# Type one-hots made only in the general path, type weights by shifts, edge operands split by chunks

## The chip, the cores and the metric

The kernel runs on one core of one Trainium2 chip. Its time is device microseconds of one execution of the whole program. The engines are TensorE (PE), VectorE (DVE), ScalarE (ACT), GpSimd (POOL) and SyncE (SP). Each has a program of its own, and they meet at semaphores and at the end of every block of the program.

## The reference, cut to what matters

A graph of 3125 nodes with 64 features and 103125 edges, sorted by target, goes through four graph layers, each followed by a layer norm. The change touches the tables made from the edge list, and the operands of the second layer, an edge convolution with a maximum over each node's edges:

```python
def _L1_gnn_ref(x, edge_index, W1, b1, W2, b2):
    row, col = (edge_index[0], edge_index[1])
    x_row = x[row]
    x_col = x[col]
    h = jnp.concatenate([x_row, x_col - x_row], axis=1)
    h = jax.nn.relu(h @ W1 + b1)
    h = h @ W2 + b2
    out = jax.ops.segment_max(h, row, num_segments=x.shape[0])
    out = jnp.where(jnp.isfinite(out), out, jnp.zeros_like(out))
    return out
```

The fourth layer is relational, with eight edge types: for each node and type a mean over the edges of that type, from counts

```python
comb = dst * num_rel + edge_type
cnt = jax.ops.segment_sum(jnp.ones(src.shape, dtype=x.dtype), comb, num_segments=num_nodes * num_rel)
```

## The kernel before

The program is a row of blocks, one after the other, with all engines meeting between two blocks. Nodes lie in W = 25 windows of 128; edges in 806 tiles of 128, padded to NT = 896, so that an edge table is a tile of 128 partitions and 896 columns.

**prepare** loads sources, targets and types of the edges as integers, makes floats of them, turns them on TensorE (L346) and keeps them as `src_t`, `dst_t` and `typ` (L284). From these VectorE makes `rowf` and `msg_row` (the row of each edge's message, L286 and L287), `src_i` (L288) and `type_hot`, eight one-hot columns for each edge in bf16 (L290). Only then, in its program's order, come the comparisons `hit` (L297, L303) with bounds that TensorE has spread (L357), and a chain of small steps to the table of windows, which SP stores (L237).

**span_tables** is a similar short block. **count_codes** packs, for each pair of nodes, the number of edges of every type into one 16-bit code: each edge is given the weight 4 to the power of its type, `edge[:, :, 2]`. Before, VectorE makes that weight as a sum over `type_hot` times 4**r (one TENSOR_SCALAR at L708 and seven SCALAR_TENSOR_TENSORs at L710). After it, the engines go into a loop of 25 turns (four spans of edges each). At a turn's head VectorE and TensorE load the first edge, the last and the place of four spans into registers (`load_row`, L451, three registers to a load) and ScalarE lays out the parameters of the next span (L781, L783). VectorE then makes one-hot tiles (L719, L721, L734, L736) for TensorE's products (L750). In the same block POOL fills the spare rows of `edge_runs` with ten stores of 1 MB (L697).

`type_hot` and `msg_row` have two other readers, count_edges and relation_sums, which stand under a condition, `when(k, 1)`: the general path, which runs where the codes don't hold the counts. In the profiled execution it isn't taken.

**edge_features** makes p = x (W1a - W1b) + b1 and q = x W1b, 128 wide for each node, by 13 products for pairs of windows (L1531). ScalarE copies p (L1541) and q (L1542) from PSUM, and the second copy raises `kept`. When all 13 are kept, SP stores q (L1440), and VectorE splits q, then p, into three bf16 parts each: cast, subtract, cast, subtract, cast, each over all 25 windows (L1508, L1510). When the three parts of q are made (`q_ok`), SP stores them (L1442), and the block ends when VectorE is through and the stores have landed. The next block, **edge_runs**, gathers rows of these parts for each edge with POOL and adds them on TensorE to products with the parts of p; it turns 220 times.

## Time and profile before

| | us |
|---|---|
| median of 3 runs | 5124.34 (5118.6 to 5125.5) |
| the profiled execution | 5122.0 |
| its span, first to last instruction | 5120.2 |
| PE busy | 3898.8 (76%) |
| DVE busy | 3000.6 (59%) |
| ACT busy | 1928.4 (38%) |
| POOL busy | 886.3 (17%) |

Shares of busy time over the whole span say little here, since each block has a limit of its own. The chain that ended last, on the page, reaches back only through the last layer norm, where a meeting of the engines cuts it. A block is read from its own stretch of the timeline: which instruction ends it, and what that one waited for.

### The profile page before, as it was taken

The page shows a single profiled execution, that of the slowest core. Times are in us where ns is not written, and L with a number is a line of the kernel's source. Part 1 is how long each engine was busy: PE and PEld are TensorE (multiplying, and loading weights), DVE is VectorE, ACT ScalarE, POOL GpSimd, SP SyncE. Part 2 cuts the span into 40 slices and gives each one's busy share as a digit, 9 for nine tenths or more (in the row PEclk, how much of TensorE's full clock was granted, in tenths as well). Part 3 has the DMA queues.
Part 4 walks back from the last instruction along what each step waited for, and adds up shares of the span by engine and source line. Part 5 has one row for each costly group of instructions (what it writes and reads, how often), then busy time and mean ns, then how long its engine had stood idle before and what let it go on. Part 6 is the DMA issues. An engine that isn't in the chain of part 4 may idle for free. (4 is left out here: it accounts for less than half of the span.)

```text
span 5120.2 us, 111920 instructions
## 1 busy us (share of the span) xinstructions
PE 3898.8 (76%) x33516; PEld 2678.1 (52%) x33731; DVE 3000.6 (59%) x6855; ACT 1928.4 (38%) x2458; POOL 886.3 (17%) x994
## 2 busy tenths in 40 slices
PE   2666667674677777776588888788888699979997
PEld 1222227673334434343344444444444599979997
DVE  6988886656333333333356555365555677767776
ACT  0111113300111111111265555455555565646664
POOL 1000000000677777776100000000000000000000
PEclk6888888896788899898599999799999899989998
DMA  2000007593566666665111111111111011111110
GB/s 100 32 32 32 32 32 267 215 248 101 126 145 144 145 144 145 145 144 117 37 65 51 52 63 51 40 52 61 54 51 64 28 45 38 45 34 39 45 38 26
DMA packets 385754, 425.73 MB, mean 83 GB/s; under 512 B 269055, under 2 KB 334710, under 8 KB 384390
## 3 DMA queue, kind: packets, MB, share of 16 engines
q1 hardware_dynamic: 221430, 277.46, 17.7%
q0 software_dynamic: 44480, 97.87, 8.1%
q10 hardware_dynamic: 119760, 49.33, 3.4%
q8 instruction: 46, 0.75, 0.1%
q14 instruction: 38, 0.31, 0.0%
HBM read 317.96 MB, written 106.12 MB: 83 GB/s over the span
## 5 line engine op out<-in xcount | busy, mean ns | idle before, releaser
L1648 POOL DMA_INDIRECT er_got<-edge_q_parts,er_now x880 | 833.6, 947 | 275.7 <-issue 259.5
L1795 DVE TENSOR_TENSOR_SCAN er_run<-er_cut,er_carry,er_out 64x512 f32 x220 | 279.8, 1272 | 444.6 <-PE er_back L1697 419.7
L750 PE MATMUL code_ps<-code_hot_l,code_hot_k 128*128 128x400 bf16 x1600 | 355.1, 363 | 222.4 <-DVE code_hot_l L721 216.6
L2692 PE MATMUL r1d_up<-r1d_xs,r1d_dig 128*128 128x193 bf16 x5000 | 435.8, 247 | 14.8 <-DVE r1d_dig L2630 14.8
L2692 PE MATMUL r0d_up<-r0d_xs,r0d_dig 128*128 128x193 bf16 x5000 | 435.6, 247 | 14.9 <-DVE r0d_dig L2630 14.9
L2692 PEld LDWEIGHTS r1d_up<-r1d_xs,r1d_dig 128*128 128x128 bf16 x5000 | 429.1, 98 | 15.7 <-issue 15.1
L2692 PEld LDWEIGHTS r0d_up<-r0d_xs,r0d_dig 128*128 128x128 bf16 x5000 | 428.9, 98 | 15.8 <-issue 15.2
L1679 PE MATMUL er_pre<-identb,er_got 128*128 128x128 bf16 x2640 | 357.4, 240 | 65.7 <-ACTq L1761 53.7
L1679 PEld LDWEIGHTS er_pre<-identb,er_got 128*128 (+1 forms) x2640 | 255.2, 104 | 238.7 <-issue 156.2
L750 PEld LDWEIGHTS code_ps<-code_hot_l,code_hot_k 128*128 128x128 bf16 x1600 | 149.2, 105 | 418.9 <-DVE code_hot_l L721 307.4
L2579 ACT ACTIVATE r1d_dig<-r1d_raw 128x3200 bf16<-128x3200 uint16 x100 | 281.4, 2862 | 199.9 <-DVE r1d_raw L2624 199.9
L2579 ACT ACTIVATE r0d_dig<-r0d_raw 128x3200 bf16<-128x3200 uint16 x100 | 281.5, 2862 | 199.7 <-DVE r0d_raw L2624 199.7
L2474 DVE CUSTOM_DVE_ANT_0 a1s_seen<-a1s_seen,a1s_rows 128x768 f32<-128x768 f32 x200 | 190.2, 988 | 270.4 <-ACT a1s_seen L2335 270.4
L2474 DVE CUSTOM_DVE_ANT_0 a0s_seen<-a0s_seen,a0s_rows 128x768 f32<-128x768 f32 x200 | 190.2, 988 | 269.0 <-ACT a0s_seen L2335 269.0
L1689 PE MATMUL er_out<-er_hid,er_w2s 128*64 (+1 forms) x440 | 272.2, 704 | 87.9 <-issue 84.8
L721 DVE TENSOR_SCALAR code_hot_l<-code_iota_l,code_low_of 128x800 bf16<-128x800 f16 x800 | 337.4, 422 | 0.0
L1734 ACT ACTIVATE er_hid<-er_pre 128x512 f32<-128x512 f32 x220 | 131.3, 597 | 454.2 <-PE er_pre L1679 424.4
L2342 ACT ACTIVATE a1s_ext<-a1s_t 128x512 f32<-128x512 f32 (+1 forms) x325 | 185.4, 578 | 291.1 <-PE a1s_t L2396 291.1
L2342 ACT ACTIVATE a0s_ext<-a0s_t 128x512 f32<-128x512 f32 (+1 forms) x325 | 185.4, 578 | 291.0 <-PE a0s_t L2396 291.0
L791 ACT ACTIVATE code_codes<-code_ps 128x800 f32 (+1 forms) x100 | 83.7, 837 | 540.7 <-PE code_ps L750 540.7
L719 DVE TENSOR_SCALAR code_hot_k<-code_iota_k,code_key_of 128x128 bf16<-128x128 bf16 x800 | 247.0, 309 | 66.4 <-PE code_ps L750 52.7
L2407 PE MATMUL a1s_o<-a1s_ext,va 128*64 128x128 f32 x2500 | 233.6, 311 | 64.3 <-ACT a1s_ext L2342 64.2
(402 smaller groups left out, 6437.4 us busy)
## 6 DMA issues: line engine op xcount, KB each, us to landing
er_line<-target_line SPq DMA_DIRECT2D x220, 128.0 KB
edge_runs<-er_rows ACTq DMA_DIRECT2D x220, 128.0 KB
pair_codes<-code_codes SPq DMA_DIRECT2D x25, 800.0 KB, 3.3
c0s_code<-pair_codes SPq DMA_DIRECT2D x25, 800.0 KB, 8.0
count_panels<-c0s_panel SPq DMA_DIRECT2D x25, 800.0 KB, 5.3
count_rows<-c0s_rows ACTq DMA_DIRECT2D x25, 800.0 KB, 6.3
c1s_cols<-count_panels SPq DMA_DIRECT2D x25, 800.0 KB, 5.9
c1s_rows<-count_rows SPq DMA_DIRECT2D x25, 800.0 KB, 7.3
```

What stands on the lines that cost most here:

```text
L719: v.tensor_scalar(hot_k[:, j, :], iota_k[:, :], key_of[u][:, j, 0:1], key_of[u][:, j, 1:2], ALU.is_equal, ALU.mult)
L721: last = v.tensor_scalar(hot_l[:, j, :], iota_l[:, :], low_of[u][:, j, 0:1], None, ALU.is_equal)
L750: last = pe.matmul(ps[u][:, c * CUT:c * CUT + HALF], keys, lows[:, c * HALF:(c + 1) * HALF], start=fresh, stop=True, skip_group_check=True)
L1648: pool.indirect_dma_start(out=got[:, i, j, :], out_offset=None, in_=k.q_parts[:, :], in_offset=bass.IndirectOffsetOnAxis(ap=now[:, i * G + ...
L1679: last = pe.matmul(pre[:, ds(half, 1), j * P:(j + 1) * P].rearrange("p a e -> p (a e)"), got[:, ds(slot, 1), j, part * H:(part + 1) * H] . ...
L1689: pe.matmul(out[:, ds(half, 1), :].rearrange("p a e -> p (a e)"), w2s[:, :], hid[:, ds(half, 1), :].rearrange("p a e -> p (a e)"), start=T ...
L1795: v.tensor_tensor_scan(run[:, :], cut[:, ds((g + (CUTS - back_)) % CUTS, 1), :] .rearrange("p a e -> p (a e)"), out[:, ds((g + back_) % 2, ...
L2342: act.activation(ext[(u + j) % 2][:, 0:2 * n * P], tps[slot(j)][:, 0:2 * n * P], ACT.Copy).then_inc(lined, 1)
L2407: last = pe.matmul(ops[u][h * D:(h + 1) * D, 0:P], k.va[:, b + i, h * D:(h + 1) * D], ext[(u + j) % 2][:, (2 * i + h) * P:(2 * i + h + 1) ...
L2474: last = v.tensor_tensor_reduce(seen[u][:, h, a:b], seen[u][:, h, a:b], rows[u][:, a:b], 1.0, 0.0, ALU.mult, ALU.add, den[u][:, h, c:c + 1])
L2579: act.activation(dig[r][:, :, :].rearrange("p s d -> p (s d)"), raw[2 * half + i // 2][:, :], ACT.Copy).then_inc(whole_a, 1)
L2692: last = pe.matmul(up[:, b, t * DST:(t + 1) * DST], dig[r][:, c, :], xs[:, c, 0:DST], start=(c == 0), stop=(c == W - 1), skip_group_check= ...
```

## The change

In **prepare**, `rowf`, `msg_row` and `type_hot` are no longer made. `typ` stays on chip as `k.typ`, and count_edges makes the three at its head, inside its condition. In **count_codes** the weight is made from integers: a tile of ones, `typ` cast to integers, shifted left by one (two times the type), the ones shifted left by that, and the result cast to `edge[:, :, 2]`. In **edge_features** ScalarE makes the first bf16 part of p and of q itself, from PSUM, with two more copies for each pair; VectorE makes the other two parts by four chunks of 8, 8, 6 and 3 windows, each as soon as its pairs are kept, p and q side by side with a `rest` of their own; SP stores the parts of q chunk by chunk.

```diff
@@ prepare
-            own.do(v.scalar_tensor_tensor(rowf[:, :], typ[:, :], float(NP), k.src_t[:, :], ALU.mult, ALU.add))
-            own.did(v.tensor_copy(k.msg_row[:, :], rowf[:, :]))
             own.did(v.tensor_copy(k.src_i[:, :], k.src_t[:, :]))
-            for r in range(NREL):
-                own.did(v.tensor_scalar(k.type_hot[:, :, r], typ[:, :], float(r), None, ALU.is_equal))
@@ count_edges, under its condition
+                own.do(v.scalar_tensor_tensor(rowf[:, :], k.typ[:, :], float(NP), k.src_t[:, :], ALU.mult, ALU.add))
+                own.did(v.tensor_copy(k.msg_row[:, :], rowf[:, :]))
+                for r in range(NREL):
+                    own.did(v.tensor_scalar(k.type_hot[:, :, r], k.typ[:, :], float(r), None, ALU.is_equal))
@@ count_codes
-            own.do(v.tensor_scalar(edge[:, :, 2], k.type_hot[:, :, 0], 1.0, None, ALU.mult))
-            for r in range(1, NREL):
-                own.do(v.scalar_tensor_tensor(edge[:, :, 2], k.type_hot[:, :, r], float(4 ** r), edge[:, :, 2],
-                                              ALU.mult, ALU.add))
+            own.did(v.memset(one_i[:, :], 1))
+            own.do(v.tensor_copy(bits_i[:, :], k.typ[:, :]))
+            own.do(v.tensor_scalar(bits_i[:, :], bits_i[:, :], 1, None, ALU.logical_shift_left))
+            own.do(v.tensor_tensor(bits_i[:, :], one_i[:, :], bits_i[:, :], ALU.logical_shift_left))
+            own.do(v.tensor_copy(edge[:, :, 2], bits_i[:, :]))
@@ edge_features
+        CHUNKS = [(0, 8), (8, 16), (16, 22), (22, W)]
...
-            sp.wait_ge(q_ok, 1)
-            sp.dma_start(k.q_parts.rearrange("(w p) h -> p w h", p=P),
-                         q_parts[:, :, :, :].rearrange("p w a h -> p w (a h)")).then_inc(stored, 16)
-            sp.wait_ge(stored, 96)
+            for n, (a, b) in enumerate(CHUNKS):
+                sp.wait_ge(q_ok, n + 1)
+                sp.dma_start(k.q_parts.rearrange("(w p) h -> p w h", p=P)[:, a:b, :],
+                             q_parts[:, a:b, :, :].rearrange("p w a h -> p w (a h)")).then_inc(stored, 16)
+            sp.wait_ge(stored, 80 + 16 * len(CHUNKS))
...
-            v.wait_ge(kept, len(PAIRS))
-            for whole_, parts in ((qs, q_parts), (k.p, k.p_parts)):
-                left = whole_
-                for part in range(3):
-                    own.do(v.tensor_copy(parts[:, :, part, :], left[:, :, :]))
-                    if part < 2:
-                        own.do(v.tensor_tensor(rest[:, :, :], left[:, :, :], parts[:, :, part, :], ALU.subtract))
-                        left = rest
-                if whole_ is qs:
-                    v.sem_inc(q_ok, 1)
+            for a, b in CHUNKS:
+                v.wait_ge(kept, (b + 1) // 2)
+                both = ((qs, q_parts, rest[0][:, 0:b - a, :]), (k.p, k.p_parts, rest[1][:, 0:b - a, :]))
+                for whole_, parts, left in both:
+                    own.did(v.tensor_tensor(left, whole_[:, a:b, :], parts[:, a:b, 0, :], ALU.subtract))
+                own.wait()
+                for whole_, parts, left in both:
+                    own.did(v.tensor_copy(parts[:, a:b, 1, :], left))
+                own.wait()
+                for whole_, parts, left in both:
+                    own.did(v.tensor_tensor(parts[:, a:b, 2, :], left, parts[:, a:b, 1, :], ALU.subtract))
+                own.wait()
+                v.sem_inc(q_ok, 1)
...
                 act.activation(k.p[:, w:w + m, :], both[:, :, 0, :], ACT.Copy)
+                act.activation(k.p_parts[:, w:w + m, 0, :], both[:, :, 0, :], ACT.Copy)
+                act.activation(q_parts[:, w:w + m, 0, :], both[:, :, 1, :], ACT.Copy)
                 act.activation(qs[:, w:w + m, :], both[:, :, 1, :], ACT.Copy).then_inc(kept, 1)
```

VectorE in prepare, before, from the copy of `typ` to the first `hit`:

```order
L284 COPY typ<-tp 128x896
L286 SCALAR_TENSOR_TENSOR rowf<-typ,src_t 128x896
L287 CAST msg_row<-rowf 128x896
L288 CAST src_i<-src_t 128x896
L290 TENSOR_SCALAR type_hot<-typ 128x896 x8
L297 TENSOR_SCALAR hit<-bc,whi 25x512
```

and VectorE at the same place in the change:

```order
L283 COPY typ<-tp 128x896
L285 CAST src_i<-src_t 128x896
L292 TENSOR_SCALAR hit<-bc,whi 25x512
L292 TENSOR_SCALAR hit<-bc,whi 25x384
L298 TENSOR_SCALAR hit<-bc,wlo 25x512
```

The first `hit` now stands right behind `src_i`.

VectorE in edge_features, before, the whole splitting, where `ef_qs` is q and `p` is p over all 25 windows (3200 columns):

```order
L1508 CAST ef_q_parts<-ef_qs 128x25x128
L1510 TENSOR_TENSOR ef_rest<-ef_qs,ef_q_parts 128x3200
L1508 CAST ef_q_parts<-ef_rest 128x25x128
L1510 TENSOR_TENSOR ef_rest<-ef_rest,ef_q_parts 128x3200
L1508 CAST ef_q_parts<-ef_rest 128x25x128
L1508 CAST p_parts<-p 128x25x128
```

and VectorE in the change, the first chunk of four and the head of the second:

```order
L1513 TENSOR_TENSOR ef_rest<-ef_qs,ef_q_parts 128x1024
L1513 TENSOR_TENSOR ef_rest<-p,p_parts 128x1024
L1516 CAST ef_q_parts<-ef_rest 128x8x128
L1516 CAST p_parts<-ef_rest 128x8x128
L1519 TENSOR_TENSOR ef_q_parts<-ef_rest,ef_q_parts 128x8x128
L1519 TENSOR_TENSOR p_parts<-ef_rest,p_parts 128x8x128
L1513 TENSOR_TENSOR ef_rest<-ef_qs,ef_q_parts 128x1024
```

The first casts are gone from VectorE, six instructions stand for each chunk, and p no longer follows q.

## Rows read from the trace of the kernel before

**Rows 1.** The page's first line: span and instructions.

```profile
span 5120.2 us, 111920 instructions
```

**Rows 2.** Timeline of prepare: start us, us, engine, line, operation, out<-in, xcount [idle before].

```profile
20.95 1.30 PE L357 MATMUL bc<-ident,t_min 128*25 128x128 f32 x8
...
22.85 1.09 DVE L286 SCALAR_TENSOR_TENSOR rowf<-typ,src_t 128x896 f32<-128x896 f32 x1
...
24.52 0.62 DVE L288 CAST src_i<-src_t 128x896 int32<-128x896 f32 x1
25.05 16.07 DVE L290 TENSOR_SCALAR type_hot<-typ 128x896 bf16<-128x896 f32 x8
40.67 0.90 DVE L297 TENSOR_SCALAR hit<-bc,whi 25x512 f32<-25x512 f32 x1
```

**Rows 3.** Timeline of the head of count_codes.

```profile
78.84 1.25 DVE L703 TENSOR_SCALAR code_block_i<-src_i 128x896 int32<-128x896 int32 x1 [4.23 <-PEq L368]
80.01 0.70 DVE L704 TENSOR_SCALAR code_key_i<-src_i 128x896 int32<-128x896 int32 x1
80.75 0.77 DVE L705 CAST code_edge<-code_key_i 128x896 f32<-128x896 int32 x1
...
82.63 1.45 DVE L708 TENSOR_SCALAR code_edge<-type_hot 128x896 f32<-128x896 bf16 x1
83.69 5.46 POOL L697 DMA_DIRECT2D edge_runs<-code_spare  x10 [0.31 <-POOL code_spare L693]
84.11 12.57 DVE L710 SCALAR_TENSOR_TENSOR code_edge<-type_hot,code_edge 128x896 f32<-128x896 bf16 x7
...
99.58 0.20 ACT L783 ACTIVATE code_key_of<-code_edge 128x16 f32 x1
...
110.12 0.31 DVE L719 TENSOR_SCALAR code_hot_k<-code_iota_k,code_key_of 128x128 bf16<-128x128 bf16 x1 [13.45 <-issue]
```

**Rows 4.** Line 451 from 96 to 111 us: min/median/max ns, first and last start.

```profile
L451 DVEq TENSOR_LOAD <-cnt_row x4: 2807/2876/2927, 97.1 to 106.8; - x4
```

**Rows 5.** Line 451 over the whole span.

```profile
L451 DVEq TENSOR_LOAD <-cnt_row x100: 741/743/2927, 97.1 to 726.4; - x100
```

**Rows 6.** Stretch: us, busy of PE, PEld, DVE, ACT, POOL, PEclk, DMA share, GB/s.

```profile
98.00:110.00 12.00, 0.00 (x0) 0.00 (x0) 0.00 (x0) 1.99 (x5) 0.00 (x0) 0.50 1.02 423
```

**Rows 7.** Timeline of edge_features.

```profile
1242.11 0.38 ACT L1541 ACTIVATE p<-ef_ps 128x256 f32<-128x256 f32 x1 [1.05 <-PE ef_ps L1531]
1242.39 0.38 ACT L1542 ACTIVATE ef_qs<-ef_ps 128x256 f32<-128x256 f32 x1
1243.82 0.38 ACT L1541 ACTIVATE p<-ef_ps 128x256 f32<-128x256 f32 x1 [1.05 <-PE ef_ps L1531]
...
1256.79 0.27 ACT L1542 ACTIVATE ef_qs<-ef_ps 128x128 f32<-128x128 f32 x1
1257.09 0.39 SPq L1440 DMA_DIRECT2D edge_q<-ef_qs  x1
...
1274.76 0.38 SPq L1442 DMA_DIRECT2D edge_q_parts<-ef_q_parts  x1
...
1288.92 3.49 DVE L1508 CAST p_parts<-ef_rest 128x3200 bf16<-128x3200 f32 x1
```

**Rows 8.** Groups by line and form: busy us, mean ns of one, idle before.

```profile
L845 DVE MEMSET xt<- 1x3200 f32 x7 | 19.1, 2725 | 23.9 <-PEq L103 8.0 <-PEq L2792 6.9 <-PEq L653 6.6
...
L1342 DVE TENSOR_TENSOR z<-agg 128x1600 f32<-128x1600 f32 x2 | 3.6, 1825 | 0.1
```

**Rows 9.** DMA queues from 1255 to 1270 us: packets, MB, share of 16 engines.

```profile
q1 hardware_dynamic: 3216, 1.64, 37.9%
```

**Rows 10.** DMA queues from 1273 to 1286 us.

```profile
q1 hardware_dynamic: 3216, 2.46, 60.3%
```

**Rows 11.** The page: the instruction queue (packets, MB, share), and a loop of edge_runs.

```profile
q8 instruction: 46, 0.75, 0.1%
...
L1795 DVE TENSOR_TENSOR_SCAN er_run<-er_cut,er_carry,er_out 64x512 f32 x220 | 279.8, 1272 | 444.6 <-PE er_back L1697 419.7
```

More of the change, by code:

```diff
@@ L124, in allocate @@
     k.vec = sb("vec", [P, W], F32)
+    k.typ = sb("typ", [P, NT], F32)
     k.cnt8 = sb("cnt8", [P, W, NREL], F32)
@@ L196, in prepare @@
         row = sb("row", [W, 4], I32)
-        typ = sb("typ", [P, NT], F32)
-        rowf = sb("rowf", [P, NT], F32)
         before_line = sb("before_line", [1, P], I16)
@@ L280, in _ @@
             v.tensor_reduce(t_max[:, :], rawf[1][:, :, :], AX.X, ALU.max).then_inc(mins, 1)
-            for j, out in enumerate((k.src_t, k.dst_t, typ)):
+            for j, out in enumerate((k.src_t, k.dst_t, k.typ)):
                 v.wait_ge(turned, j + 1)
@@ L479, in count_edges @@
         high = sb("high", [P, NT], F32)
+        rowf = sb("rowf", [P, NT], F32)
         iota_l = sb("iota_l", [P, LO], F16)
@@ L668, in count_codes @@
         key_i = sb("key_i", [P, NT], I32)
+        one_i = sb("one_i", [P, NT], I32)
+        bits_i = sb("bits_i", [P, NT], I32)
         edge = sb("edge", [P, NT, 3], F32)
@@ L1392, in edge_features @@
         qs = sb("qs", [P, W, H], F32)
-        rest = sb("rest", [P, W, H], F32)
+        rest = [sb(f"rest{n}", [P, 8, H], F32) for n in range(2)]
         q_parts = sb("q_parts", [P, W, 3, H], BF16)
```

## The prediction

> **What bounds the kernel now.** The program is a row of blocks with a meeting of all engines between them, so a microsecond taken from what ends a block comes off the span of 5120.2 us [rows 1], and one taken elsewhere does not. I read the timeline of the three blocks that the change touches, then line 451, the register loads, then the DMA queues.
>
> In prepare, VectorE runs without a pause from `rowf` to the first `hit`, and the product that `hit` needs was ready at 20.95 + 1.30 = 22.25 us [rows 2]: VectorE alone sets that stretch. In count_codes VectorE makes the weights until 84.11 + 12.57 = 96.68 us, and then stands still for 13.45 us, put down to "issue" [rows 3]. That stillness is four register loads in a row of 2.81 to 2.93 us each [rows 4], where the same load elsewhere in the loop takes 0.74 [rows 5]. They are slow while the DMA engines are full (share 1.02, 423 GB/s, [rows 6]) with the fill that POOL began to issue at 83.69 [rows 3]. In edge_features ScalarE waits for TensorE before each pair, one pair in 1.71 us (1242.11 to 1243.82); VectorE's splitting starts only when the last copy is done at 1257.06, and ends at 1288.92 + 3.49 = 1292.41; the store of q's parts goes out at 1274.76 [rows 7].
>
> **prepare.** Gone from VectorE's path: `rowf` and `msg_row`, 24.52 - 22.85 = 1.67 us, and eight `type_hot`, 40.67 - 25.05 = 15.62 [rows 2]. `src_i` stays; the first `hit` would start at about 23.4, after the product's 22.25, so no new wait opens. Everything behind it in the block is a chain through VectorE, TensorE and two small transfers and moves as a whole: -17.3 us (16.5 to 18.5, the ends being an estimate for the few TensorE steps that meet the clock at another moment). The three moved makers stand under a condition that the profiled run does not take, and cost nothing.
>
> **count_codes.** Gone: 82.63 to 96.68, 14.05 us [rows 3]. Added: a memset of 896 columns, 2725 x 896 / 3200 = 0.76 [rows 8]; a cast from float to integer as `src_i`, 0.62 [rows 2]; a shift by a constant as at L704, 0.70, at most 1.25 as at L703; a cast into the strided `edge` as at L705, 0.77 [rows 3]. The shift of one tensor by another is in no row. Its nearest row with two full sources in whole columns is `rowf`, 1.09 [rows 2], which I take; the dearest is L710 at 12.57 / 7 = 1.80 [rows 3]. With five waits of 0.03 (84.08 to 84.11) the sum is 4.1 us, at most 5.35. Saved: -9.95 (8.7 to 10.5).
>
> What is late next? The loads. They now begin at about 86.7 on the old axis, again behind the fill's start at 83.69 (POOL's work moves with the block, not with VectorE's), and need 13.4 us as before, so they end at about 100, still inside the fill, which fills the engines at least to 110 [rows 6]. The price of the loads is thus the same and the whole 9.95 is kept. ScalarE's two layouts end 3.1 us after VectorE's last weight (99.78, [rows 3]) and stay hidden behind the loads. TensorE loads the same registers at the same time.
>
> The Trainium skill (Runtime: NRT & Kernel Launch, "Instruction fetch mechanics") prices such a load at about 200 ns per register. These load three, so 0.6 us; the trace agrees away from the fill (0.743) and not under it (2.876). If the page's price held in the changed kernel, the four loads would take some 3 us, and the sum would be about 57 instead of 47; the row decides.
>
> **edge_features.** ScalarE gets two more copies for each pair. Copies follow each other at 0.28 us (1242.11 to 1242.39) and last 0.38 [rows 7]; four take 3 x 0.28 + 0.38 = 1.22 us, under the 1.71 of a pair. A copy that writes bf16 from float PSUM has no row here; even at twice the price the four take about 1.8, some 0.1 us over a pair. So ScalarE stays behind TensorE by two copies, 0.6 us at the end: the last pair is kept at 1257.7.
>
> VectorE: 3200 columns take 3.49 [rows 7] and 1600 take 1.825 [rows 8], so 1.04 ns a column and 0.16 fixed. A chunk of 8 windows (1024 columns) has six instructions of 1.23, one of 6 has six of 0.96, one of 3 six of 0.56. The fourth pair is kept at 1242.11 + 1.22 = 1243.3; chunk one ends at 1250.7, chunk two (its pairs are kept at 1250.2) at 1258.1, chunk three at 1263.9, chunk four at 1267.2.
>
> The stores now end the block. In SP's program the store of q comes first and waits for all 13 pairs, so all chunks of parts queue behind it, at 1257.7 and not earlier. Before, q kept the DMA engines busy for 37.9% of 15 us, 5.7 us [rows 9], and the parts for 60.3% of 13 us, 7.8 us [rows 10]; the two lay apart, now they lie end to end. Nothing starves: chunk four is issued at 1267.3, before its turn. 1257.7 + 5.7 + 7.8, and an estimated 1.2 us for start and completion, give 1272.4 against 1292.41: -20.0. Ends: -25.2 if the stores overlap better and VectorE's 1267.2 decides; -12 if the smaller stores run at half the speed (15.6 us for the parts).
>
> The last end is what a rule would say that speaks against the split: the Trainium skill (DMA: Bandwidth & Descriptors, "Measured") wants transfers of 1 MiB or more for three quarters of the peak, and the chunks are smaller. It was measured on loads from HBM issued by GpSimd; no row here has such small stores in a line. By it the sum would be about 39 instead of 47.
>
> **Sum.** 17.3 + 9.95 + 20.0 = 47.2 us. Span 5120.2 - 47.2 = 5073.0. The profiled execution took 5122.0, 1.8 more than its span, so 5074.8; from the median of 5124.3 it is 5077.1. I take 5076.
>
> **Rivals.** (1) *The fill swallows the second term.* If the loads did not have a price of their own but waited for the DMA engines to go quiet, the loop would start at 110 on the old axis whatever VectorE does, and 9.95 would be lost: 5086. For: the first tile comes just as the fill runs out [rows 3, 6]. Against: four loads of nearly equal length [rows 4]; a wait for the end would make one long load and three short ones. (2) *The stores of edge_features are slower in pieces*, as priced above: 5084. For: SP's order puts 4.1 MB in one line behind the last pair. Against: queued stores hide each other's start. (3) *Slower than before: a hot loop falls across a page of code.* VectorE's program grows and its loops shift. The instruction queue brought 46 packets in 0.1% of 16 engines' span, 0.001 x 16 x 5120.2 / 46 = 1.8 us each [rows 11]. Were one to be fetched again at each of the 220 turns of edge_runs, with nothing to hide it, that is 392 us: 5468. It decides from 47.2 / 1.8 = 26 unhidden fetches. Against: 46 packets for all loops of the span, so no loop fetches at each turn now, and the shift is a dozen instructions. The Trainium skill (Runtime: NRT & Kernel Launch, "Instruction fetch mechanics") says that a taken branch whose target lies outside the two pages held forces such a fetch; the trace shows no loop that does it. (4) *No gain*: all three blocks ended by something that I did not see; 5123. Against: each has its ending instruction in rows.
>
> **How the numbers follow.** The forecast 0.80, rival 1 0.08, rival 2 0.08, rival 3 0.02, rival 4 0.02. A comparison of this kernel can tell about 0.2%, 10 us, from no change; the forecast and rivals 1 and 2 are faster by more. Faster 0.96, same 0.02, slower 0.02. The range: the ends of the terms, at most 18.5 + 10.5 + 25.2 = 54 saved, and 16.5 + 8.7 + 12 = 37, from runs between 5118.6 and 5125.5, give 5065 to 5088 at the outermost; all ends will not meet, and I take 5067 to 5086.
>
> **What would show it.** In the changed profile the first `hit` starts at about 23.4 us. The weights of count_codes take about 4 us; four loads of some 2.8 us follow; the first tile is 27 us earlier than 110.12. ScalarE still waits for TensorE at each pair; VectorE ends its chunks some 5 us before the last store of parts lands; edge_features takes 20 us less. I am wrong if the loads are longer than 3 us or wait for the fill's end, if ScalarE's four copies exceed the pair's 1.71, or if any loop of the later blocks turns slower than before.

## The result, and the profile after

| | before | changed |
|---|---|---|
| median, us | 5124.34 (5 runs, 5118.6 to 5126.0) | 5063.56 (5 runs, 5061.2 to 5064.9) |
| profiled execution | 5122.0 | 5064.41 |
| its span | 5120.2 | 5062.7 |

The ratio is 0.9883, with a 95% interval of 0.987 to 0.9897: faster by 60.8 us. The forecast was 5076 with a range of 5067 to 5086, so the direction was right and the time lies 3.4 us below the range.

The page's first line of the changed kernel:

```profile
span 5062.7 us, 111952 instructions
```

**Prepare and count_codes.** The timeline of the changed kernel (start us, us, engine, line, operation, out<-in, xcount [idle before]), first VectorE in prepare, then the head of count_codes, the weights and the first tile; it answers to [rows 2, 3]:

```profile
22.21 0.63 DVE L285 CAST src_i<-src_t 128x896 int32<-128x896 f32 x1
22.75 0.73 DVE L292 TENSOR_SCALAR hit<-bc,whi 25x512 f32<-25x512 f32 x1
...
61.23 1.25 DVE L705 TENSOR_SCALAR code_block_i<-src_i 128x896 int32<-128x896 int32 x1 [4.38 <-PEq L363]
...
65.25 0.81 DVE L710 MEMSET code_one_i<- 128x896 int32 x1
65.98 0.56 DVE L711 CAST code_bits_i<-typ 128x896 int32<-128x896 f32 x1
66.57 0.65 DVE L712 TENSOR_SCALAR code_bits_i<-code_bits_i 128x896 int32<-128x896 int32 x1
67.26 1.09 DVE L713 TENSOR_TENSOR code_bits_i<-code_one_i,code_bits_i 128x896 int32<-128x896 int32 x1
68.38 0.77 DVE L714 CAST code_edge<-code_bits_i 128x896 f32<-128x896 int32 x1
82.33 0.31 DVE L722 TENSOR_SCALAR code_hot_k<-code_iota_k,code_key_of 128x128 bf16<-128x128 bf16 x1 [13.18 <-issue]
```

The first `hit` comes 17.9 us earlier than in [rows 2], the weights take 3.9 us in place of 14.05, and the first tile comes at 82.33 in place of 110.12 [rows 3]: 27.8 us earlier. VectorE still stands still for 13.18 us ahead of it. The register loads there (line 446 now; min/median/max ns, first and last start) answer to [rows 4]:

```profile
L446 DVEq TENSOR_LOAD <-cnt_row x4: 2696/2800/2923, 69.6 to 79.1; - x4
```

and the stretches under and behind them (us, busy of PE, PEld, DVE, ACT, POOL, PEclk, DMA share, GB/s) to [rows 6]:

```profile
70.00:82.00 12.00, 0.00 (x0) 0.00 (x0) 0.00 (x0) 1.99 (x5) 1.88 (x4) 0.50 1.01 408
82.00:90.00 8.00, 6.40 (x21) 2.86 (x22) 7.67 (x27) 0.00 (x0) 0.00 (x0) 0.53 1.01 421
```

The loop starts at 82 us while the fill keeps the DMA engines full until 90: the loads have a price under it, they do not wait for its end. (TensorE's clock in these rows, PEclk, is a share of its higher level: 1.00 is 2.4 GHz, 0.50 is 1.2 GHz.)

**edge_features.** Its timeline in the changed kernel: ScalarE's first copy of p, its four copies of the fourth pair and the first of the fifth, VectorE's first chunk, SP's stores, VectorE's last instruction, and POOL's first of edge_runs; it answers to [rows 7]:

```profile
1209.36 0.39 ACT L1549 ACTIVATE p<-ef_ps 128x256 f32<-128x256 f32 x1 [12.28 <-PE ef_ps L1539]
...
1214.48 0.39 ACT L1549 ACTIVATE p<-ef_ps 128x256 f32<-128x256 f32 x1 [0.49 <-PE ef_ps L1539]
1214.76 0.38 ACT L1550 ACTIVATE p_parts<-ef_ps 128x256 bf16<-128x256 f32 x1
...
1215.29 0.40 ACT L1552 ACTIVATE ef_qs<-ef_ps 128x256 f32<-128x256 f32 x1
1215.72 1.23 DVE L1513 TENSOR_TENSOR ef_rest<-ef_qs,ef_q_parts 128x1024 f32<-128x1024 f32 x1 [5.36 <-ACT ef_qs L1552]
1216.18 0.39 ACT L1549 ACTIVATE p<-ef_ps 128x256 f32<-128x256 f32 x1 [0.50 <-PE ef_ps L1539]
...
1218.12 0.69 DVE L1516 CAST ef_q_parts<-ef_rest 128x1024 bf16<-128x1024 f32 x1
...
1230.05 0.39 SPq L1444 DMA_DIRECT2D edge_q<-ef_qs  x1
1230.48 9.43 SPq L1447 DMA_DIRECT2D edge_q_parts<-ef_q_parts  x4
...
1236.27 0.55 DVE L1519 TENSOR_TENSOR p_parts<-ef_rest,p_parts 128x384 bf16<-128x384 f32 x1
...
1246.18 0.16 POOL L1651 IOTA er_node<- 128x25 f32 x1 [1174.30 <-ACTq L1735]
```

A copy into bf16 costs what one into float costs (0.38 to 0.40), a pair still takes 1.70 us, and ScalarE still waits 0.5 us for TensorE at each. SP's stores begin at 1230.05; their packets run without a pause from 1230.98 to 1244.5, and VectorE is through at 1236.8, 7.7 us before the last of them. Two stretches show the rate, first in the one store of the parts before, then in the pieces of the changed kernel (columns as above):

```profile
1276.00:1282.00 6.00, 0.00 (x0) 0.00 (x0) 5.93 (x3) 0.00 (x0) 0.00 (x0) 0.50 1.04 327
```

```profile
1240.00:1244.00 4.00, 0.00 (x0) 0.00 (x0) 0.00 (x0) 0.00 (x0) 0.00 (x0) 0.50 1.04 324
```

327 GB/s in one piece, 324 in pieces: the smaller stores are not slower here.

**Where the rest came from.** From the first copy of q to the first one-hot of edge_runs it is 64.6 us before and 44.1 after: -20.5. (Half a microsecond of that is the order of the copies, since q is now the fourth of a pair; from the first copy of p, which before starts as in the row below, it is 64.9 and 45.0: -19.9.)

```profile
1236.99 0.38 ACT L1541 ACTIVATE p<-ef_ps 128x256 f32<-128x256 f32 x1 [12.39 <-PE ef_ps L1531]
```

So at edge_runs' start the two traces stand 47.6 us apart, the forecast sum (47.2). That close agreement is luck: from the first tile of count_codes to the first copy of p the same work takes 1126.9 us in this trace of the kernel before and 1121.5 in another (e3), so a different pair would show 42. The other 10 us come later, in blocks that the change does not touch. The stretches of attention 2 (from POOL's first copy of a window's q to the first transposition of the next block) and of relation 1 behind it, before:

```profile
3305.60:4052.10 746.50, 600.61 (x4476) 356.11 (x4476) 432.05 (x1310) 428.21 (x577) 7.23 (x25) 0.90 0.16 55
4059.50:4577.00 517.50, 473.21 (x5350) 466.46 (x5350) 364.02 (x580) 298.55 (x150) 0.00 (x0) 0.97 0.12 40
```

and changed:

```profile
3260.90:3997.20 736.30, 587.95 (x4475) 347.35 (x4475) 432.07 (x1310) 429.18 (x577) 7.28 (x25) 0.92 0.16 56
4004.70:4520.70 516.00, 473.22 (x5350) 466.48 (x5350) 363.98 (x580) 298.58 (x150) 0.00 (x0) 0.98 0.12 40
```

VectorE and ScalarE are as busy as before (432 and 429 us); TensorE does the same work at a higher granted clock, 0.92 for 0.90, and attention 2 ends 10.2 us sooner. The turns show how. Stretches from one `a1s_top` to the next, two turns of the kernel before:

```profile
3697.09:3725.64 28.55, 23.51 (x183) 13.98 (x179) 16.80 (x52) 17.06 (x23) 0.29 (x1) 0.92 0.17 60
3725.64:3755.16 29.52, 24.48 (x183) 14.61 (x179) 16.80 (x52) 17.03 (x23) 0.29 (x1) 0.90 0.16 54
```

and three of the changed kernel:

```profile
3674.23:3703.82 29.59, 24.48 (x183) 14.62 (x179) 16.80 (x52) 17.03 (x23) 0.29 (x1) 0.90 0.16 55
3703.82:3732.44 28.62, 23.48 (x195) 13.85 (x191) 16.79 (x52) 17.62 (x24) 0.29 (x1) 0.99 0.17 59
3732.44:3759.54 27.10, 22.00 (x169) 12.99 (x167) 16.79 (x52) 16.57 (x23) 0.29 (x1) 0.92 0.17 58
```

Before, from the third turn on, the turns alternate between 29.5 and 28.6 us nearly to the end of the block (below: the rhythm of two, 29.05 on average). In the changed kernel a turn of 27.1 comes as every third (the rhythm of three, 28.4 on average). Two turns of before hold 58.1 - 2 x 27.1 = 3.9 us more than undisturbed ones, and three of the changed kernel 85.3 - 3 x 27.1 = 4.0: the same disturbance, once in three turns instead of once in two. Its place is the pause that TensorE makes in each turn, in the timeline of the changed kernel:

```profile
3695.88 2.95 ACT L2337 ACTIVATE a1s_no_row<-a1s_no_row,a1s_huge 128x3200 bf16<-128x3200 bf16 x1
...
3700.90 1.12 PE L2417 MATMUL a1s_o<-a1s_ext,va 128*64 128x128 f32 x8 [2.78 <-ACT a1s_ext L2352]
...
3729.51 0.66 PE L2417 MATMUL a1s_o<-a1s_ext,va 128*64 128x128 f32 x8 [2.78 <-ACT a1s_ext L2352]
```

ScalarE makes the mask of a later window in one piece of 2.95 us, and TensorE waits 2.78 us for the layout behind it. After that pause the same eight products take 1.12 us in one turn (the granted clock is at its lower level, 1.2 GHz) and 0.66 in the next (2.4 GHz).

### The profile page after: what moved, and what is told of

Read it like the earlier page. It is cut to its first block and busy times, and to the rows that moved or that the text cites. A ratio compares the mean times of both kernels' runs of the same rounds, so it can differ in the third digit from the quotient of the medians.

```text
span 5062.7 us, 111952 instructions
## 1 busy us (share of the span) xinstructions
PE 3884.1 (77%) x33516; PEld 2667.9 (53%) x33731; DVE 2956.6 (58%) x6856; ACT 1937.1 (38%) x2484; POOL 886.7 (18%) x994
## 3 DMA queue, kind: packets, MB, share of 16 engines
q1 hardware_dynamic: 221478, 277.46, 17.9%
## 5 line engine op out<-in xcount | busy, mean ns | idle before, releaser
L1805 DVE TENSOR_TENSOR_SCAN er_run<-er_cut,er_carry,er_out 64x512 f32 x220 | 279.7, 1271 | 447.4 <-PE er_back L1707 426.1
L2417 PE MATMUL a0s_o<-a0s_ext,va 128*64 128x128 f32 x2500 | 234.0, 312 | 64.7 <-ACT a0s_ext L2352 64.7
```

What stands on the lines that cost most here:

```text
L1805: v.tensor_tensor_scan(run[:, :], cut[:, ds((g + (CUTS - back_)) % CUTS, 1), :] .rearrange("p a e -> p (a e)"), out[:, ds((g + back_) % 2, ...
L2417: last = pe.matmul(ops[u][h * D:(h + 1) * D, 0:P], k.va[:, b + i, h * D:(h + 1) * D], ext[(u + j) % 2][:, (2 * i + h) * P:(2 * i + h + 1) ...
```

## The experiments

"Attention 2" below is the stretch from the first `a1s_qw` to the next block, read from each kernel's own trace. (The expectations of e1 to e4 count it over a shorter stretch, 733 us before and 722 changed.) "Two", "three" and "mixed" are the rhythms of its turns; the last two columns are read from one trace, the time is the median of the runs.

| kernel | time, us (runs) | attention 2 | turns |
|---|---|---|---|
| before | 5124.3 (5) | 746.5 | two |
| before, again (e3) | 5121.3 (1) | 746.2 | two |
| tables alone (e1) | 5097.3 (4) | 749.5 | two |
| split alone (e2) | 5097.4 (4) | 743.0 | mixed |
| changed | 5063.6 (5) | 736.3 | three |
| changed, 10 copies later (e4) | 5058.8 (4) | 735.1 | three |
| changed, 20 (e5) | 5073.3 (1) | 744.2 | three, from the sixth turn |
| changed, 30 (e6) | 5068.3 (1) | 735.9 | three |
| before, 10 copies later (e7) | 5125.4 (1) | 748.3 | two |
| before, 20 (e8) | 5132.7 (1) | 751.1 | two |
| before, VectorE's code 11 further (g1, g3) | 5109.9 (1), 5117.0 (10) | 739.4, 746.6 | mixed, mixed |
| changed, VectorE's code 32 further (g2) | 5067.0 (1) | 742.8 | mixed |
| before, VectorE's 11 and ScalarE's 26 further (h1) | 5111.4 (8) | 732.7 | three |
| changed, mask in pieces (m1) | 4918.7 (4) | 670.4 | 24.8 and 26.4 |
| before, mask in pieces (m2) | 4961.7 (4) | 668.1 | 24.8 and 26.3 |

### The halves, and the kernel before again: e1, e2, e3

e1 is the changed kernel with edge_features of before, e2 the kernel before with the changed edge_features; e3 is the kernel before.

> The edits of prepare and count_codes alone; edge_features as before. Theory 1 (the local terms are as forecast, and the 10 us beyond them come from the moment at which attention 2 begins, by the clock that its turns then meet): prepare and count_codes give 27 us, edge_runs starts some 27 to 28 us earlier than before, and attention 2 takes anything between 722 us (as in the changed kernel) and 738 (as attention 1): 5124 - 27 = 5097, from 5086 to 5102. Theory 2 (the 10 us belong to the split of edge_features, by the code or the addresses that it moves): attention 2 takes 733 us as before, 5097. Theory 3 (they belong to the edits of the tables): attention 2 takes 722 us, 5086.

> The split of edge_features alone; prepare and count_codes as before. Theory 1: edge_features gives 20 us, edge_runs starts 20 us earlier than before, and attention 2 takes anything between 722 and 738 us: 5124 - 20 = 5104, from 5093 to 5109. Theory 2: attention 2 takes 722 us, 5093. Theory 3: attention 2 takes 733 us, 5104.

> The kernel before once more, for a second trace. Theory 1: attention 2 again takes 733 us within some 4 us, since it begins at nearly the same moment; the 7 us by which the runs of before differ show as differences in blocks whose turns meet the low clock. Theories 2 and 3: attention 2 takes 733 us exactly as before, and nothing but noise differs.

Measured: e1 5097.31, ratio 0.9953 (0.9937 to 0.997), e2 5097.35, the same ratio, against 5122.14 for before on that chip. Each half gives 24.8 us, together 49.6; the whole change gives 60.8. The local terms are there in each: the first tile of e1 stands at 81.4 us, and e2 needs 44.6 from its first copy of q to edge_runs, for 64.6 before. The 11 us that are missing from the sum belong to neither half: attention 2 takes 749.5 in e1, and 743.0 in e2, where a turn of 27.0 comes now and then. So theory 2 and theory 3 in their plain form (one half owns it) are out. e3, the same kernel as before, shows how far single stretches move from run to run: attention 1, the like block ahead, took 732.6 in the first trace and 736.6 in e3, attention 2 746.5 and 746.2.

### The moment at which attention 2 begins: e4 to e8

```diff
         def _(act):
...
                 act.activation(k.va[:, w:w + m, :], both[:, :, 0:H], ACT.Copy)
+                if name == "a1f" and w + m == W:
+                    for i in range(10):
+                        act.activation(pause[:, i, :], both[:, 0, H:KV], ACT.Copy)
```

> The changed kernel with ten more small copies by ScalarE (into a tile that nobody reads) at the end of the features of attention 2, so that this attention begins some 2 us later (10 copies of 0.18 to 0.28 us). Theory 1: attention 2 no longer takes 722.5 us but some other length up to 738, and the time goes from 5063.6 to anything between 5065 and 5081. Theories 2 and 3 (the length of attention 2 is a matter of what the change moved in code or memory, not of the moment): 722.5 us again, 5065.6.

> The changed kernel with 20 small copies by ScalarE (into a tile that nobody reads) at the end of the features of each attention's second layer, 2.1 us by the 1.04 us that ten of them took. Theory 1 (the turns of an attention fall into one of two rhythms, 29.5 and 28.6 us by turns, or 27.1, 29.6 and 28.6, by the moment at which they meet the low clock): attention 2 may be in either, from 735 to 750 us, from the first turn of its features' end to the next block; 5060 to 5078. Theory 2 (the better rhythm belongs to the change, by code or memory): the rhythm of three again, 735 to 737 us, 5063 to 5066.

> The same with 30 copies, 3.1 us. Theory 1: either rhythm, 5061 to 5079. Theory 2: the rhythm of three, 5064 to 5067.

> The kernel before with ten such copies, 1.04 us later into attention 2. Theory 1: attention 2 may fall into the rhythm of three, and the kernel gets faster though work was added: 5113 to 5125. Theory 2: the rhythm of two again, 746 us, 5122 to 5125.

> The kernel before with 20 such copies, 2.1 us. Theory 1: either rhythm, 5114 to 5126. Theory 2: the rhythm of two, 5123 to 5126.

Ten copies took 1.04 us, not 2. e4 came out faster than the changed kernel, below every range that it was given; e5 to e8 are one run each. All three late versions of the changed kernel fall into the rhythm of three, both late versions of the kernel before into the rhythm of two. Only the first few turns differ (e5 loses 8 us in them). Theory 1, that the moment decides, falls: what decides came with the whole change, and stayed when the moment was moved.

### The place of the programs in their code: g1, g2, g3, h1

The work of attention 2 is the same in all kernels, but the change moves VectorE's program by 11 instructions up to there (and two separate waits) and ScalarE's by 26. g1 and g3 (the same kernel, run twice) put 11 memsets of one column into the kernel before where VectorE waits for the first product; h1 adds 26 copies of one column by ScalarE, which waits there too; g2 puts 32 memsets into the changed kernel.

```diff
         def _(act):
+            for i in range(26 if name == "a0f" else 0):
+                act.activation(pause_a[:, i:i + 1], k.ident[:, 0:1], ACT.Copy)
...
         def _(v):
+            for i in range(11 if name == "a0f" else 0):
+                v.memset(pause[:, i:i + 1], 0.0)
```

> The kernel before with 11 memsets of one column by VectorE at the head of the features of attention 1, where VectorE waits some 10 us for the first product: no time, but VectorE's later program then lies as many instructions further on as in the changed kernel (its list up to attention 2 counts 1903 instructions before and 1914 in the change). Theory 2 (the rhythm of three belongs to where VectorE's loop lies in its code): attention 2 in the rhythm of three, 735 to 738 us, about 5112. Theory 1 (the moment), and theory 4 (a detail of the whole change other than VectorE's place): the rhythm of two, 746 to 750, 5117 to 5126.

> The changed kernel with 32 such memsets, 1946 instructions up to attention 2. Theory 2: the rhythm of three may break, attention 2 at 746 us and the whole at 5074. Theory 4: the rhythm of three stays, 735 to 738 us, 5061 to 5066. Theory 1: either.

> The kernel before with 11 idle memsets of one column by VectorE ahead of attention 1, once more and in rounds, since one run of it gave 5109.9. If the place of VectorE's program decides (theory 2): 5108 to 5114, attention 2 between 735 and 742 us. If the one run was chance (theory 1): between 5110 and 5126 from run to run.

> The same, and 26 copies of one column by ScalarE at the head of the features of attention 1, where ScalarE waits for the first product: VectorE's and ScalarE's programs then lie as many instructions further on as in the changed kernel (11 and 26). Theory 2, with both programs: attention 2 in the rhythm of three as in the changed kernel, 735 to 738 us, 5106 to 5112. Theory 1: any rhythm. Theory 4 (something else of the change): the rhythm of two, 746 to 750, 5117 to 5126.

h1 measured 5111.41 (5106.6 to 5116.3) against 5121.85 (5116.6 to 5128.7), ratio 0.9978 (0.9967 to 0.9988): 10 us faster than the kernel before, though it only does more. Its attention 2:

```profile
3306.50:4039.20 732.70, 584.33 (x4475) 345.11 (x4475) 432.07 (x1310) 429.04 (x577) 7.28 (x25) 0.93 0.16 56
```

It begins at 3306.5, for 3305.6 before, and falls into the rhythm of three with the same turns as the changed kernel. The trace is of the fastest of eight runs, which lie 10 us apart; whether the slower ones keep the rhythm throughout is not shown. VectorE's place alone is not enough: g3 gives 5117.0 (5108.9 to 5122.8), ratio 0.9988 (0.9978 to 0.9997), above the 5108 to 5114 that it was expected at, and the two traces of that one kernel hold 739.4 and 746.6 us, with turns of 27.0 strewn in. g2, moved on by 32, loses the clean rhythm too. The idle instructions end before attention 1 begins and don't delay it (49.0 us from its block's first transposition to its first copy of q, 49.4 before); what they leave behind is the place of the code. (They also need a small tile each, as the copies of e7 and e8 do, which kept the rhythm of two.)

ScalarE's place alone did not bring the rhythm of three either: e7 and e8 move it by 10 and 20. It did change the turns, though. At the end of the loop's body, two turns, ScalarE's next instruction starts 0.14 to 0.15 us after its branch in the kernel before (also in e1, e3, g1 and g3), and 0.24 to 0.28 wherever its program was moved, each in ten of its eleven branches: in the changed kernel and its versions, in e2, h1, e7 and e8. All traces with the clean rhythm of three have the longer step, and so do e7 and e8, with the rhythm of two. The same number of 26 for ScalarE with VectorE where it was has not been run, and no exact place of ScalarE's is needed: e4, e5 and e6 moved it 10 to 30 further and kept the rhythm.

So the places of the two programs together tip the turns from one rhythm to the other; that is what these runs show, and how surely from run to run is not shown. How is open beyond ScalarE's 0.1 us: VectorE's next instruction follows the loop's branch at 0.29 us at the least in both kernels, the branch itself takes 50 to 74 ns before and 50 to 63 in the changed kernel, and in the 20 us ahead of the pause TensorE is as busy (17.6 to 17.7 us, from the eighth turn of the changed kernel on) in turns in which the clock then falls as in turns in which it doesn't.

### The pause that the clock falls at: m1, m2

```diff
                     for j in range(a, b):
                         line(w, u, j)
-                    if c == 1 and following is not None:
-                        mask(w + 2, u)
+                        if c in (1, 2) and following is not None:
+                            mask_part(w + 2, u, j - CHUNK[1][0])
```

`mask_part` makes one of seven pieces (six of 448 columns, one of 512) of what `mask` makes at once.

> The changed kernel with ScalarE's mask of the next window but one (one activation of 3200 columns, 2.95 us, behind which TensorE idles 2.8 us in each turn) cut into seven pieces, one behind each of the seven lines of chunks two and three. If TensorE's low clock follows this pause, and costs the turns 27.1 to 29.6 us their difference: the turns take 27 us or less, the rhythms vanish, and each attention takes some 30 to 70 us less: 5063 less 60 to 140, 4920 to 5000. If the pause has nothing to do with it, the turns take what they took, or more by seven times ScalarE's fixed cost: 5060 to 5080.

> The kernel before with the same cut of the mask. If the change's 61 us are 47 us of its three blocks and the rest a matter of the rhythm of attention 2 (and some 2 us of the heads of the relation blocks), the difference to the changed kernel with the cut mask is 47 to 50 us, and attention 2 takes the same time in both within 2 us. If the change makes attention 2 faster by itself, the difference is again about 60.

m1 measured 4918.68 (4914.5 to 4921.3), ratio 0.9598 (0.9582 to 0.9614); m2 4961.65 (4957.6 to 4964.8), ratio 0.9681 (0.9665 to 0.9698). Two turns of m1, and in its timeline a piece of the mask and TensorE's wait where it paused 2.78 us:

```profile
3558.95:3583.76 24.81, 22.00 (x181) 12.93 (x179) 16.80 (x53) 17.91 (x30) 0.29 (x1) 1.00 0.19 66
3583.76:3610.13 26.37, 23.52 (x181) 13.74 (x179) 16.80 (x53) 18.03 (x30) 0.29 (x1) 0.94 0.18 64
```

```profile
3580.58 0.66 ACT L2344 ACTIVATE a1s_no_row<-a1s_no_row,a1s_huge 128x448 bf16<-128x448 bf16 x1
3580.83 0.66 PE L2425 MATMUL a1s_o<-a1s_ext,va 128*64 128x128 f32 x8 [0.48 <-ACT a1s_ext L2360]
```

An undisturbed turn takes 24.8 us, 2.3 less than 27.1: that is the pause. The rhythms of two and three are gone, though not every fall of the clock; each attention takes 66 to 82 us less, more than the 30 to 70 forecast, and the changed kernel 145 in all, some 115 of them the pause itself (50 turns of 2.3). For the case the second number counts: with attention 2 nearly equal in both kernels (670.4 and 668.1), the change is worth 4961.65 - 4918.68 = 43 us, not 61, and less than the 47 to 50 that were expected. The two traces lie 43.4 apart: the first tile 27.6 earlier, edge_features 19.9 less from the first copy of p, the work between them 5.1 more, attention 2 2.3 more, and the rest 3.4 less. Some 3 of the 5.1 are the next point; the remaining 2 are within what this stretch moves from run to run of one kernel (1121.5 and 1126.9 above).

### The skip of count_edges

All nine traces of kernels with the one-hots made in prepare, and all ten with them made under the condition, agree on one more difference. VectorE's first instruction behind the two skipped blocks, before:

```profile
983.26 0.18 DVE L1333 TENSOR_SCALAR c0r_deg<-deg 128x25 f32<-128x25 f32 x1 [8.39 <-PEq L1194]
```

and changed:

```profile
956.57 0.18 DVE L1336 TENSOR_SCALAR c0r_deg<-deg 128x25 f32<-128x25 f32 x1 [11.26 <-PEq L1197]
```

VectorE idles 8.4 to 8.9 us there in the nine and 11.2 to 12.4 in the ten. "PEq" names the engine that arrived last at the end of the second block: TensorE's own branch over that block takes 3.4 us in both. What differs lies ahead of it, in VectorE's branch over count_edges. Its body is now ten instructions longer, and VectorE's program ahead of it thirteen shorter. The branch and VectorE's next instruction (its drain at the block's end; min/median/max ns, first and last start), before:

```profile
L57 DVEq COMPARE_BRANCH  x1: 62/62/62, 977.5 to 977.5; - x1
L471 DVEq DRAIN  x1: 56/56/56, 978.1 to 978.1; - x1
```

and changed:

```profile
L57 DVEq COMPARE_BRANCH  x1: 56/56/56, 948.4 to 948.4; - x1
L466 DVEq DRAIN  x1: 52/52/52, 951.5 to 951.5; - x1
```

From the branch's end to the next instruction it is 0.55 us in each of the nine traces, and 2.7 to 3.7 in the ten. The other engines wait for it. Whether the longer body or the moved place makes it dearer was not separated.

The same kind of step is what moved the relation blocks. VectorE's branch over the general path of the first of them (relation_sums) is followed by its next instruction after 2.8 to 3.1 us in before, e1, e3, e7, e8 and m2, and after 1.2 to 1.5 in all others but g2, where it is 0.5 there and 1.2 in the second block in place of some 2.9. Eleven idle instructions far ahead were enough for it (g1, g3). The stretch from attention 2's end to the end of the span follows: 1068.0 to 1068.4 us in the first six, 1065.4 to 1066.8 in the others, 1063.5 in g2. So here the place of VectorE's program sets the price of a branch.

The Trainium skill (Runtime: NRT & Kernel Launch, "Instruction fetch mechanics") says that a taken branch to a target outside the two pages of code held forces a fetch. Waits of 1.2 to 3.7 us behind taken branches, longer or shorter by where the code lies, are of the kind that this would give; that they are such fetches, no row shows.

### The prices that the forecast rested on: f1, f2

f1 spreads the fill over the first ten turns, f2 puts q's store behind two chunks of the parts.

```diff
             for n in range((MOST - SURE) * G // SPARE):
+                pool.wait_ge(laid, n * SETS + SETS)
                 pool.dma_start(spares[n], spare[:, :]).then_inc(filled, 16)
```

```diff
-            sp.wait_ge(kept, len(PAIRS))
-            sp.dma_start(k.q.rearrange("(w p) h -> p w h", p=P), qs[:, :, :]).then_inc(stored, 16)
             for n, (a, b) in enumerate(CHUNKS):
+                if n == 2:
+                    sp.wait_ge(kept, len(PAIRS))
+                    sp.dma_start(k.q.rearrange("(w p) h -> p w h", p=P), qs[:, :, :]).then_inc(stored, 16)
```

> The changed kernel with the ten stores of the fill in count_codes spread out: POOL waits for the layouts of the fourth span of a turn before each, so that one store of 1 MB goes out in the middle of each of the first ten turns. If the register loads at the loop's head are long because the fill keeps the DMA engines full (the prediction's reading), the first four take 0.75 us each instead of 2.8, the first tile comes some 8 us earlier, and of the later loads few are hit: 5055, some 8 us less than the changed kernel, give or take the rhythms of the later blocks. If the loads at the loop's head are long for another reason (first fetch of code, say), they stay at 2.8 us and the time stays at 5063.

> The changed kernel with the store of q in edge_features put behind the first two chunks of the parts, in place of before them. If the stores end the block as the prediction says (they start only when all pairs are kept, and lie end to end), they now start some 8 us earlier, at the end of chunk one, and VectorE's last chunk and a short store behind it end the block: some 4 to 6 us less, 5058. If the smaller stores were slow by themselves (rival 2), or VectorE's chunks ended the block, 0 to 1 us less, 5063.

The loads of f1 at the loop's head, and its first tile:

```profile
L446 DVEq TENSOR_LOAD <-cnt_row x4: 742/755/1012, 69.5 to 73.2; - x4
```

```profile
74.30 0.31 DVE L723 TENSOR_SCALAR code_hot_k<-code_iota_k,code_key_of 128x128 bf16<-128x128 bf16 x1 [5.22 <-issue]
```

With nothing on the DMA engines (share 0.00 from 69 to 74 us) the four loads take 0.76 each in place of 2.80, and the first tile comes 8.0 us earlier: the fill was their price. Of the 8 us edge_runs still sees 7.2, and the total 2.5 (5061.09; 5060.6 to 5063.0; 5055 was expected): attention 2 took 739.6, 3.3 more. f2's stores go out in this order:

```profile
1223.74 7.21 SPq L1448 DMA_DIRECT2D edge_q_parts<-ef_q_parts  x2
1231.90 0.36 SPq L1446 DMA_DIRECT2D edge_q<-ef_qs  x1
1235.46 3.64 SPq L1448 DMA_DIRECT2D edge_q_parts<-ef_q_parts  x2
```

The first store goes out 8 us before the pairs are all kept, and the way from the first copy of q to edge_runs falls from 44.1 to 40.4 us. So the stores do end the block; that the smaller ones are not slow is shown by their rate above. The total did not follow: 5065.65, from 5063.4 to 5074.0, against 5063.56, where 5058 was expected.

### All three edits: f4

> The changed kernel with all three edits: the mask in seven pieces, the fill spread out, q's store behind two chunks of the parts. If they lie on separate parts of the path, they add: 4918.7 (mask alone), less 8 us for the first tile of count_codes (82.3 to 74.3 with the fill spread out) and 3.7 for edge_features (44.1 to 40.4 from the first copy of q to edge_runs): 4907, from 4902 to 4912. If the later blocks' rhythms give a gain back, as the spread fill alone gave 2.5 us in place of 8: 4912 to 4920.

4903.56 (4901.6 to 4906.8), ratio 0.9573 (0.956 to 0.9586): the mask in pieces, the spread fill and the order of stores add up, 160 us under the changed kernel. With the pause gone, both attentions take the same in m1 and f4 within 0.3 us, and a gain of the front is no longer taken back: m1 less f4 is 15.1 us, where 11.7 were forecast. The surplus need not be a further gain of the edits: the largest part of it in the two traces lies between the first tile and edge_features (5.6 us), a stretch that moves by nearly as much between two runs of one kernel.

## Why the prediction was right, and where it was wrong

**prepare, -17.3 forecast: right.** The first `hit` came 17.9 us earlier, with `src_i` ahead of it and no new wait; at the head of count_codes 17.6 are left (78.84 to 61.23).

**count_codes, -9.95: right.** The first tile came 27.8 us earlier, 17.6 of them from ahead of the block, so 10.2 here. The weights took 3.9 (forecast 4.1), the shift of one tensor by another 1.09 (taken from `rowf`'s 1.09), the loads 2.80 (2.88). That the loads have a price under the fill, and do not wait for its end (rival 1), is shown by the loop's start in the middle of it and by f1.

The price of 200 ns a register that the prediction cited (the Trainium skill, Runtime: NRT & Kernel Launch, "Instruction fetch mechanics") is nearly met where the fill is away: f1's 0.755 for three, 250 ns each. Under the fill it is not met. The 8 us that f1 gained are most of the 10 that the prediction said this price would add.

**edge_features, -20.0: right, with one duration wrong inside it.** The stretch gave 19.9 from the first copy of p, the pairs were kept when forecast (1230.05 + 27.6 = 1257.65, for 1257.7), and the stores end the block, lying end to end: 13.5 us of packets for the 5.7 + 7.8 of the sum. The 1.2 us for start and completion stood on no row; in the change 0.9 pass from the first store's issue to its first packet, and 1.6 from the last packet to POOL's first instruction of edge_runs. VectorE's cast of 1024 columns took 0.69 us and not the 1.23 worked out from 3200 columns in 3.49 (the subtractions took their 1.23), so its chunks end 7.7 us before the stores and not 5. It hides behind them and changed nothing. Rival 2 (slow pieces at half the speed, 39 in place of 47) falls: the pieces run at 324 GB/s, the one store before at 327.

**"The three moved makers stand under a condition that the profiled run does not take, and cost nothing": wrong, +3 us.** Instructions that are skipped take no time of their own, but in every kernel that had them there VectorE went on 2.7 to 3.7 us after its branch over them, in place of 0.55.

**The step that failed is the first sentence of the working**, that a microsecond taken from what ends a block comes off the span, with the range made of the three terms' ends alone. It takes the blocks that aren't touched as fixed. They were not. From trace to trace: -27.8 to the first tile, +0.2 from there to the first copy of p (the skip's +2.9 in it, taken back by the run-to-run spread of that stretch), -19.9 in edge_features, 0.0 from there to the features of attention 1, +2.9 in attention 1 and the features beside it, -10.2 in attention 2 and -2.7 behind it make -57.5; the medians, 60.8 apart, add the spread of the runs. The +3 of attention 1 means nothing, since it takes 732.6 and 736.6 us in two runs of the kernel before. What is beyond the runs' spread and was put at nothing is the skip (+3), attention 2 (-10) and VectorE's branch in the first relation block (1.6 of the 2.7). The range should have held the 18 us by which attention 2 alone moves between kernels with the same work in it (732.7 to 751.1 in the table); the trace of before hinted at that, with turns of 27.1, 28.6 and 29.5 us of one and the same work. That the three terms were right is shown by their own stretches and by the halves; that the traces stood 47.6 us apart at edge_runs, as forecast, was luck.

**Rival 3 (a hot loop across a page of code): no.** The scan of edge_runs takes 1271 ns in its 220 turns, for 1272, and the instruction queue brought the same 46 packets as in [rows 11]. But the place of code did move the time: by single branches between blocks, and by the rhythm of attention 2.

## What to carry to other kernels

A block whose turns have several lengths for the same work is a source of gains and losses of its own: its spread belongs into the range of every edit ahead of it, and a small edit is judged by stretches of the trace, not by the total alone. Two controls tell such a shift from a gain: the edit's instructions without its effect (idle ones in the same number), and both kernels with the sensitive block calmed. And before shaving the front, look at where TensorE pauses in a loop: one activation cut into seven pieces gave 145 us, more than twice what the whole change gave. And code that is skipped still lies in the program: look at what its skip costs.

## What the runs showed of the hardware

- With 11 idle instructions in VectorE's program and 26 in ScalarE's, a loop behind them took 732.7 us in place of 746.5 (h1, one trace; total 0.9967 to 0.9988 in eight runs), with fewer of its turns at the low clock. What in the code's place does it stays open.
- A register load under a full set of DMA engines took 2.8 us, 0.75 without.
- A branch of VectorE's over a block of code was followed by the next instruction after 0.55 us in nine traces, and after 2.7 to 3.7 in the ten in which the block had ten more instructions inside and the program ahead of it thirteen fewer. Another such branch took 2.8 to 3.1, 1.2 to 1.5 or 0.5 us, by where the program lay.
- Four stores of 0.3 to 0.8 MB in a line behind one of 1.6 MB moved at 324 GB/s, one store of 2.5 MB at 327.
- A cast from float to bf16 took 0.67 ns a column in the new chunks (1024 columns in 0.69 us), and 1.09 over the old whole (3200 in 3.49). The chunk of 6 windows took 0.56 for 768 columns, that of 3 took 0.55 for 384: the even numbers of windows (8, 6) went at under 0.75 ns a column, the odd ones (3, 25) above 1. Whether the even number is the reason was not tried.
